# Two of six shared-expert sums move from ScalarE and GpSimd to VectorE, and a fourth gather moves ahead of the expert loop

### What does this kernel compute?

```python
# x already holds the residual after the attention (4096 tokens, width 128)
h = _layernorm(x, ln_g, ln_b).reshape(Tn, D)
logits = h @ Wr
top_vals, top_idx = jax.lax.top_k(logits, TOP_K)          # TOP_K = 2, 7 experts
gates = jax.nn.softmax(top_vals, axis=-1)
...
xe = jnp.zeros((E_ROUTED, CAPACITY, D), h.dtype).at[idx, pos_c].set(h[tok], mode='drop')
a = jnp.einsum('ecd,edf->ecf', xe, W1)
b = jnp.einsum('ecd,edf->ecf', xe, W3)
ye = jnp.einsum('ecf,efd->ecd', jax.nn.silu(a) * b, W2)
...
routed = jnp.zeros((Tn, D), h.dtype).at[tok].add(out_slots)   # ye times gate, summed by token
shared = jax.nn.silu(h @ W1s) * (h @ W3s) @ W2s
return x + routed + shared
```

### What does the change do?

The bank of the fifth and the sixth shared chunk (c = 4 and 5) is no longer copied by ScalarE and added by GpSimd: `join_shared` on VectorE adds the bank to `x_sb` in one instruction. The first join stands ahead of `lower_weights(1)`, the second behind `lower_unit(EARLY)`. GpSimd gathers four experts ahead of its loop in place of three, and in the loop expert e + 4 ahead of the scatters of expert e. The waits on `emptied` are renumbered.

```diff
--- before.py
+++ after.py
@@ -255,6 +255,7 @@
         out_stored = sem("out_stored")
         x1_stored = sem("x1_stored")
         emptied = sem("emptied")
+        joined = sem("joined")
         last_copied = sem("last_copied")
         from_ready = sem("from_ready")
         blocks_placed = sem("blocks_placed")
@@ -271,7 +272,7 @@
         FIRST_WEIGHT = 10
         COUNT_SLOT = 8
         TABLE_SLOTS = {17: (0,), 18: (1, 2), 19: (3, 4), 20: (5, 6), 21: (7,)}
-        AHEAD = 3
+        AHEAD = 4
         FIRST_ADDED = 6
 
         CHUNKS_OF_SLOT = (2, 3), (), (4,), (5, 6, 7)
@@ -412,7 +413,10 @@
                 sp.wait_ge(x1_ready, (c + 1) * CH)
                 sp.dma_start(out_tiles[:, c * CH:(c + 1) * CH, :], x_sb[:, c * CH:(c + 1) * CH, :]).then_inc(x1_stored, 16)
             for c in range(FIRST_ADDED):
-                sp.wait_ge(summed, c + 1)
+                if c < EARLY - 2:
+                    sp.wait_ge(summed, c + 1)
+                else:
+                    sp.wait_ge(joined, c - EARLY + 3)
                 sp.dma_start(out_tiles[:, c * CH:(c + 1) * CH, :], x_sb[:, c * CH:(c + 1) * CH, :]).then_inc(out_stored, 16)
             sp.wait_ge(scattered, 16 * EB * E)
             sp.wait_ge(added, 16 * (NC - FIRST_ADDED + 1))
@@ -596,8 +600,6 @@
 
             for e in range(AHEAD):
                 gather(e)
-                if e < 2:
-                    add_shared(EARLY - 2 + e)
             pool.wait_ge(table_ready, 1)
             pool.wait_ge(x1_stored, 16 * (NC - FIRST_ADDED))
             pool.wait_ge(out_stored, 16 * (FIRST_ADDED + 1))
@@ -615,7 +617,7 @@
                 pool.dma_start(out_tiles[:, first:last, :], x_sb[:, first:last, :], accum_op=ALU.add).then_inc(added, 16)
 
             for c in range(FIRST_ADDED, NC - 1):
-                pool.wait_ge(emptied, c + 1)
+                pool.wait_ge(emptied, c - 1)
                 add_rows(c * CH, (c + 1) * CH)
             for half in range(2):
                 pool.wait_ge(last_copied, half + 1)
@@ -793,14 +795,14 @@
                     if k == 2:
                         pe.wait_ge(table_ready, 1)
                     else:
-                        pe.wait_ge(emptied, EARLY if k == (EARLY - 1) % 2 else EARLY - 1)
+                        pe.wait_ge(joined, 2 if k == (EARLY - 1) % 2 else 1)
                 elif n < LATE:
                     pe.wait_ge(ye_ready, (n - 1 - EARLY) * EB + k + 1)
                 elif k == 0:
                     if n < LATE + 2:
                         pe.wait_ge(ye_ready, (E - 1) * EB + n % 2 + 1)
                     else:
-                        pe.wait_ge(emptied, EARLY + n - LATE - 1)
+                        pe.wait_ge(emptied, EARLY - 2 + n - LATE - 1)
 
             def down(n, k):
 
@@ -886,7 +888,7 @@
                     pe.wait_ge(xe_ready, E)
                 for k in range(CH):
                     if k == CH - 1 and not last:
-                        pe.wait_ge(emptied, NC - 1)
+                        pe.wait_ge(emptied, NC - 3)
                     for f in (FB - 1,) if last else range(FB - 1):
                         ins = pe.matmul(last_bank(k), gated[:, n % 2, f, k * P:(k + 1) * P], w2_sb[:, E, f, :],
                                         start=(f == 0), stop=(f == FB - 1))
@@ -1021,9 +1023,7 @@
                     if f == 0 and EARLY <= n + 1 <= LATE:
                         split_weights(n + 2 - EARLY)
                 if n + 1 == EARLY:
-                    empty_bank(EARLY - 2)
                     split_unit(EARLY)
-                    empty_bank(EARLY - 1)
                 if n == 2:
 
                     act.wait_ge(gate_exp_in, 1)
@@ -1330,6 +1330,12 @@
                 at_least(dve, up_done, (EARLY + e - 1) * FB)
                 dve.tensor_scalar(xe_t[:, e % 2, :, :], bank[7][:, 0:EB * P].rearrange("p (k n) -> p k n", k=EB),
                                   g_col[:, 0:1], b_col[:, 0:1], ALU.mult, ALU.add).then_inc(xe_ready, 1)
+
+            def join_shared(c):
+                dve.wait_ge(down_done, down_count(c + 1))
+                rows = x_sb[:, c * CH:(c + 1) * CH, :]
+                given = bank[4 + c % 2][:, :].rearrange("p (k d) -> p k d", k=CH)
+                dve.tensor_tensor(rows, rows, given, ALU.add).then_inc(joined, 1)
 
             def lower_weights(m):
                 dve.wait_ge(w_high_ready, m + 1)
@@ -1397,6 +1403,7 @@
             read_table()
             gate_slot(5, 2)
             gate_slot(5, 3)
+            join_shared(EARLY - 2)
             lower_weights(1)
             scale_slots(0)
             lower_unit(EARLY)
@@ -1408,6 +1415,8 @@
                 s = e * EB + k
                 dve.tensor_scalar(ye[:, e % 2, k, :], down_bank(n, k), slot_gate[:, s:s + 1], None,
                                   ALU.mult).then_inc(ye_ready, 1)
+
+            join_shared(EARLY - 1)
 
             dve.wait_ge(table_ready, 1)
             for e in range(E):
```

### What does the profiler show before the change?

How to read it: one execution, slowest core, us unless ns; L and a number is a source line. 1 busy time by engine, 2 the same in 40 slices (tenths; PEclk the granted TensorE clock), 3 DMA queues, 4 the chain that set the end, 5 groups by cost and what they waited for, 6 DMA issues and landing times.

```text
span 300.1 us, 11104 instructions
## 1 busy us (share of the span) xinstructions
PE 268.1 (89%) x4585; PEld 224.0 (75%) x4585; DVE 220.9 (74%) x484; ACT 158.0 (53%) x310; POOL 160.2 (53%) x318
## 2 busy tenths in 40 slices
PE   3799998999999999997889997789978998699990
PEld 2467775787777777766668896688868998698890
DVE  4868997999899888989566868977656776465421
ACT  2357777677677777786652264323253443353220
POOL 5355565355545454689371213211885888766643
PEclk9999999999999999999999999999999999999998
DMA  6921333233333331002234011011231333233326
GB/s 181 300 82 40 110 107 106 59 109 108 109 109 107 93 101 47 4 2 74 72 104 121 3 35 35 0 37 38 61 79 36 41 40 46 43 30 27 26 20 70
DMA packets 27890, 21.12 MB, mean 70 GB/s; under 512 B 2544, under 2 KB 24816, under 8 KB 27840
## 3 DMA queue, kind: packets, MB, share of 16 engines
q1 hardware_dynamic: 23072, 17.12, 19.4%
q0 software_dynamic: 4768, 3.28, 8.8%
HBM read 14.23 MB, written 6.16 MB: 68 GB/s over the span
## 4 chain that ended last, share of the span: by engine, by line
PE 62%; DVE 14%; POOL 8%; issue 7%; ACT 3%; DMA 3%; POOLq 0%; DVEq 0%; ACTq 0%
PE turned_probs L670 9%; PE scores L662 7%; PE bank L685 7%; PE turned_probs L814 6%; PE scores L783 5%; PE scores L785 4%; PE scores L784 4%; PE bank L642 4%; PE scores L656 4%; POOL out_rows L611 3%; PE bank L638 3%; POOL shared_room L593 3%; PE bank L639 3%; PE bank L701 2%; DVE gated L1325 2%
## 5 line engine op out<-in xcount | busy, mean ns | idle before, releaser
L988 ACT ACTIVATE silu<-scores 128x512 f32<-128x512 f32 (+1 forms) x60 | 32.3, 540 | 79.3 <-PE scores L785 79.3
L1325 DVE TENSOR_TENSOR gated<-silu,scores 128x512 f32<-128x512 f32 (+1 forms) x60 | 37.0, 616 | 38.8 <-ACT silu L988 37.2
L511 POOL TENSOR_TENSOR k_masked<-qk,slot_mask 128x512 f32<-128x512 f32 x32 | 33.3, 1040 | 51.1 <-issue 35.5
L783 PE MATMUL scores<-unit_parts,w_high 128*128 128x512 f32 (+1 forms) x120 | 48.0, 400 | 6.9 <-DVE unit_parts L1173 3.6
L909 ACT ACTIVATE probs_t<-turned_probs 128x1024 f32<-128x1024 f32 x32 | 32.8, 1024 | 31.4 <-PE turned_probs L670 31.3
L1098 DVE TENSOR_REDUCE row_max<-scores 128x16 f32<-128x1024 f32 x32 | 39.2, 1225 | 12.6 <-PE scores L662 11.5
L814 PEld LDWEIGHTS turned_probs<-w_sb,gated 128*128 128x128 f32 x336 | 43.1, 191 | 3.7 <-DVE gated L1325 1.6
L814 PE MATMUL turned_probs<-w_sb,gated 128*128 128x128 f32 x336 | 44.1, 275 | 1.0 <-DVE gated L1325 1.0
L785 PE MATMUL scores<-unit_parts,w_low 128*128 128x512 f32 (+1 forms) x120 | 43.6, 363 | 0.0
L784 PE MATMUL scores<-unit_parts,w_high 128*128 128x512 f32 (+1 forms) x120 | 43.5, 363 | 0.0
L611 POOL DMA_INDIRECT out_rows<-ye,to_row x21 | 33.1, 1576 | 13.8 <-DMA out_rows<-ye,to_row 6.0
(11 more groups left out here) (190 smaller groups left out, 460.9 us busy)
## 6 DMA issues: line engine op xcount, KB each, us to landing
w_sb<-in_w SPq DMA_DIRECT2D x21, 256.0 KB, 2.9
xc_t<-in_turned SPq DMA_DIRECT2D x32, 128.0 KB, 2.2
out_rows<-x_sb SPq DMA_DIRECT2D x8, 256.0 KB, 2.3
normed<-t_low SPq DMA_DIRECT2D x4, 256.0 KB, 2.7
normed<-shared_room SPq DMA_DIRECT2D x4, 256.0 KB, 2.6
x_sb<-in_x SPq DMA_DIRECT2D x2, 256.0 KB, 3.8
x_sb<-in_x SPq DMA_DIRECT2D x1, 512.0 KB, 5.5
shared_room<-normed,from_row POOLq DMA_INDIRECT x21, 2.6
```

The costliest lines, as they stand in the source:

```text
L783: pe.matmul(into, w_high[:, m % 2, k, columns], high, start=True, stop=False)
L1325: dve.tensor_tensor(gated[:, n % 2, f, 0:width], silu[:, f % 2, 0:width], bank[2 * (f % 2) + 1][:, 0:width], ALU.mult).then_inc(gated_read ...
```

### How long did it take before?

| | |
|---|---|
| time, median of 3 runs | 301.7 us (300.74 to 303.57) |
| profiled execution | 301.82 us, of which the span is 300.1 us |
| granted TensorE clock | 0.996 of full speed |
| PE busy | 268.1 us (89%) |
| DVE busy | 220.9 us (74%) |
| ACT busy | 158.0 us (53%) |
| POOL busy | 160.2 us (53%) |
| gather of 128 rows, L593, on POOL | x21, mean 1009 ns |
| scatter-add of 128 rows, L611, on POOL | x21, median 1566 ns; issue to landing 3.2/3.3/4.5 us (min/median/max) |

### Faster or slower?

Faster: a run takes 1.3% less time than it did.

The changed kernel took 298.88 us (median of 4 runs, 297.41 to 300.29), beside 302.53 us (300.74 to 303.57, 4 runs) for the kernel before: ratio 0.9872, 95% interval 0.9828 to 0.9916. The profiled execution of the changed kernel took 300.29 us with a span of 298.6 us. The forecast of 298.4 us lies 0.5 us off.

What follows compares the result with a forecast made beforehand. The prediction took TensorE to set the routed experts' pace, held up by GpSimd's late gathers (3.4 us). Less 0.1 to 0.2 us for scatter waits, the sum was 301.7 - 3.3 = 298.4 us, range 297.3 to 300.4.

Steps and rivals of the forecast that it cites:

- The two rates: Routed experts: TensorE's transposes stand 7.19 us apart, GpSimd's gathers and scatters cost about 9.6 us an expert, eating up its lead.
- the cost of the late gathers: Ahead of the last expert's transposes: they begin at 261.16 us where two TensorE steps would give 257.73, costing 3.4 us.
- Where the last gather goes: GpSimd's queue: the last gather goes out near 250 us and lands near 252.6, five microseconds before it is needed.
- Does it fit in front: GpSimd before the first scatter: two additions of about 1.3 us leave, three gathers (3.9 us) enter, 2.1 us were idle.
- What the joins cost VectorE: First join about 0.7 us against 1.09 us idle before xe_t, second during the silu wait: nothing gained, nothing lost.
- The term that was mis-sized: Each expert's scatters wait for the last landing, 7.1 us an expert, hardly under TensorE's 7.19: 0.1 to 0.2 us off.
- Behind the last transposes: Everything behind 261 us follows TensorE and moves forward with it.

### Why was the prediction right?

**The main cause.** In the kernel before, TensorE waited twice, 3.2 us in all, ahead of its transposes of the sixth and seventh expert for rows whose gathers stood behind scatter-adds in GpSimd's queue. Issuing every gather one expert earlier removes exactly these waits. With the gathers of a fourth expert ahead of the loop alone, and nothing moved to VectorE, 2.9 us of the 3.2 us were won (first gather to end, 89.9 to 87.0 us; timed 0.9956 of the kernel before, interval 0.9918 to 0.9994, and 2.2 to 2.4 us less in runs with a like clock). With the two additions moved alone nothing was won (1.0045, interval 1.0003 to 1.0087; 302.58 against 302.38 us with a like clock). Both together gave 0.9872 in one comparison and 0.9893 in another. And with the gathers put later in place of earlier, two experts ahead, TensorE's waits for gathers rose to 19.7 us and the kernel took 325.0 us.

**The two rates.** The prediction gave TensorE a step of 7.19 us for an expert and GpSimd's queue a round of 9.6 us; the trace before has rounds of 9.5 us (scatters starting at 240.78, 250.29 and 259.81 us). GpSimd, busy only 53% of the whole span, was thus the slower engine among the experts, and its lead of three experts ran out at the sixth. After the change TensorE kept its 7.2 us to the last transposes (244.88, 252.11, 259.29 us). This step held: at full clock the last transposes came 3.5 us earlier, counted from the first gather, where the prediction had put the cost of the late gathers at 3.4 us.

**Where the last gather goes.** It was expected near 250 us, with its rows ready five microseconds before their use. It went out at 250.17 us, and the transposes came at 259.29 us, so with 2.6 us to the landing the rows were ready 6.5 us ahead. This step held.

**Does it fit in front.** Two additions of 1.3 us leave GpSimd and three gathers of 1.25 us (with the gap) enter. At full clock the idle time ahead of the first scatter shrank from 2.11 to 0.86 us, and the scatter kept its place 20.0 us behind the first gather, so the step held. (The changed kernel's first profile shows 2.01 us there, but in it the lower clock had made the scatter's input late.) This is what the move to VectorE is for. Without it GpSimd had none of that idle time, the first scatter went out 2 us later, and TensorE waited 0.4 us because VectorE had to wait for a buffer of `ye`, the expert outputs that a scatter still read. The joins are worth 0.3 us by the profiles (87.0 to 86.7 us) and 0.8 us by the few timed runs at full clock (298.21 to 297.39 us), and only beside the earlier gathers.

**What the joins cost VectorE.** The prediction put 0.7 us against 1.09 us of idle time. The first join took 0.68 us and yet VectorE's idle time ahead of `xe_t` grew, from 1.09 to 1.57 us, since the `w_low` subtractions beside it fell from 2.36 to 1.29 us once GpSimd no longer added at the same time. That saving wasn't foreseen and lies off the path. The second join fell into VectorE's wait of 2.11 us for the first expert's silu, as predicted, and left 1.51 us of it.

**The term that was mis-sized.** 0.1 to 0.2 us were taken off for scatters that wait for the landing of the expert before. The wait is there, 1.9 to 2.1 us on GpSimd ahead of each of the last experts' scatters. The prediction's sum for their round, 2 x 1.87 + 3.3, makes 7.04 and not 7.1 us, and the measured rounds were 7.2 to 7.3 us with five experts gathered ahead, so they are no shorter than TensorE's step of 7.19 us. But TensorE never saw this wait: with five experts gathered ahead the first scatter went out another 3.2 us later and the time was the same, 0.9883 of the kernel before. So the term was zero here. The Trainium skill, in "DMA: Bandwidth & Descriptors", section "Anatomy of one DMA — SWDGE (gpsimd) path", puts most of such a DMA's fixed cost into its completion, not its issue. The trace agrees only in part: of a scatter-add's 3.3 us from issue to landing 1.56 us pass in the issue on GpSimd and about 1.7 us behind it.

**Behind the last transposes.** The prediction let everything there move forward unchanged. At full clock it grew from 38.9 to 39.2 us, so 0.3 us of the 3.5 us were lost again. The trace doesn't show what brings this about. It happens to take the place of the term above, which is luck in the sum.

**What the sum left out.** In the changed kernel's first profile only 1.5 us of the gain show in the span (300.1 to 298.6 us). The granted clock fell at 226 us and twelve matmuls took 3.63 us in place of 2.08 us. A second profile of the kernel before, from another execution, had the same fall (0.57 between 225.49 and 229.50 us) and a second one of the changed kernel had none, so the change does not bring it about. From the first gather to the end the profiles with the fall are 1.1 us (before) and 1.5 us (changed) longer than those without, and the runs of the kernel before with a mean clock of 0.986 to 0.992 have a median 1.8 us above those with 0.995 or more (302.38 and 300.62 us). At equal clock the profiles differ by 3.2 us and by 2.9 us, and the timed runs at full clock by 3.2 us, close to the 3.3 us of the forecast. The range had room for the clock, though the prediction did not name it. That the first measured medians lie so near it is partly luck: 298.88 us is the median of four runs that spread over 2.9 us, and the difference to the kernel before was 3.65 us (302.53 to 298.88), from a start that the prediction had put at 301.7 us.

### What carries over to other kernels?

Where an engine's queue serves both the loads that another engine needs next and the stores of what that engine just made, compare the two rates in that stage, not over the span. If the queue is slower per step, its lead melts by the difference of the two at each step, and the wait shows only when the lead is gone. Moving the loads one step earlier in the queue cost nothing here, where there was idle time ahead of the first store; see that the freed time (here two additions) is really put to use, as freeing it alone brought nothing. And don't price a lead that is too short by the queue's own work alone: once stores wait for products that stand behind the loads, both engines idle in turn, and here a round took 14 us where the queue's work was 9.6 us.

### What did the runs show of the hardware?

TensorE's granted clock fell to half of full speed (0.50 from 226 to 229 us in the second profile of the kernel before), from the 2.4 GHz level to the 1.2 GHz level, near 226 us in three of seven profiles of kernels with three or more experts gathered ahead. In all of them TensorE had been idle for 1.2 us up to about 219 us and for 1.6 us just before the fall; the same two idle stretches (1.2 to 1.3 and 1.6 us) without a fall are in the other four. What decides it isn't shown. The Trainium skill, in "TensorE: Matmul & The Clock Gate", section "What's actually happening", says that the gate follows how busy the array was recently, and that the number of matmuls that run at the lower clock varies between runs of one kernel. The trace agrees with the second: the same kernel kept the clock in one execution and lost it in another.

VectorE's subtraction of two operands in SBUF slowed while GpSimd added: before, then after (timelines of both at 214 us).

```profile
213.75 2.36 DVE L1337 TENSOR_TENSOR w_low<-w_sb,w_high 128x512 fp32r<-128x512 f32 x2
214.09 1.47 POOL L574 TENSOR_TENSOR x_sb<-x_sb,t_low 128x512 f32<-128x512 f32 x1
```

```profile
213.97 0.68 DVE L1338 TENSOR_TENSOR x_sb<-x_sb,turned_probs 128x512 f32<-128x512 f32 x1
...
214.56 1.29 DVE L1343 TENSOR_TENSOR w_low<-w_sb,w_high 128x512 fp32r<-128x512 f32 x2
...
217.42 0.68 DVE L1331 TENSOR_SCALAR xe_t<-bank,g_col,b_col 128x384 f32<-128x384 f32 x1 [1.57 <-PE bank L824]
```

The pair took 2.36 us beside GpSimd's addition and 1.29 us without it. This holds in all eight profiles: 2.36 us in the three where GpSimd adds at that time, 1.28 or 1.29 us in the five where it does not. The gathers that GpSimd issued instead didn't slow it visibly. The addition was slowed as well, to 1.47 us, where the next one took 1.31 us. The Trainium skill, in "GPSIMD Engine Reference", section "8. Key points", names this contention for VectorE instructions with two SBUF inputs; the trace agrees.
